# The recurrence's output summed in two parts, and half of the next operands made ahead of r

### What is the reference?

```python
def step(S, inp):
    qt, kt, vt, gt, bt = inp
    S = S * jnp.exp(gt)[..., :, None]
    u = (vt - jnp.einsum('bhk,bhkv->bhv', kt, S)) * bt[..., None]
    S = S + kt[..., None] * u[..., None, :]
    ot = jnp.einsum('bhk,bhkv->bhv', qt, S)
    return (S, ot)
...
o = kda_scan(q, k, v, g, beta)
go = (hidden_states @ Wga @ Wgb).reshape(B, T, H, D)
o = rmsnorm(o, o_norm_w) * jax.nn.sigmoid(go)
o = o.reshape(B, T, H * D) @ Wo
x = x + 0.5 * _L0_ffn_ref(_layernorm(x, axis=-1), ...)
x = x + _L0_attn_ref(_layernorm(x, axis=-1), ...)
...
```

### Which lines change?

The state's part of the output (odd chunks) is formed directly behind r, ahead of U's second half, and r itself moves to another PSUM bank. U's part of the output, all eight chunks, is formed behind level 0 of the next step; in the last step the even chunks are done ahead of U's second half and the odd ones at the end. The diagonal products of the next step move behind U's second half. VectorE makes the even chunks of both operands and of the next V ahead of r, the odd chunks behind the right side; level 0 no longer waits for the output, but for ScalarE's copy of U.

```diff
@@ -664,7 +664,7 @@
                 if l == 1:
 
                     act.wait_ge(diag_done, s)
-                    act.wait_ge(kq0_done, 3 * s)
+                    act.wait_ge(kq0_done, 4 * s)
                     tap(s, 0, qc, (0,))
                 if l == 2:
                     tap(s, 1, kc, (0,))
@@ -1038,30 +1038,27 @@
                     dve.wait_ge(kst_done, s)
                 nc.vector.tensor_tensor(KS, kc, rk, ALU.mult).then_inc(qk_done, 1)
 
-            def front_decayed(s):
-                dve.wait_ge(qk_done, s + 1)
-                dve.wait_ge(silu_done, 3 * s + 1)
-                dve.wait_ge(ab_done, s + 1)
-                if s > 0:
-                    dve.wait_ge(r_done, s)
-                nc.vector.tensor_tensor(KQ[:, 0, :], KS, ab, ALU.mult).then_inc(kq0_done, 1)
-                chunks = [ap.rearrange("p (b j t) -> p b j t", b=G, j=2) for ap in (KQ[:, 1, :], qc, D[0])]
-                for j in range(2):
+            def front_decayed(s, j):
+
+                if j == 0:
+                    dve.wait_ge(qk_done, s + 1)
+                    dve.wait_ge(silu_done, 3 * s + 1)
+                    dve.wait_ge(ab_done, s + 1)
+                for k, (src, decay) in enumerate(((KS, ab), (qc, D[0]))):
                     if j == 1 and s > 0:
-                        front_values(s)
-                        dve.wait_ge(o_done, s)
-                    new, q, decay = (ap[:, :, j, :] for ap in chunks)
-                    nc.vector.tensor_tensor(new, q, decay, ALU.mult).then_inc(kq0_done, 1)
-
-            def front_values(s):
+                        dve.wait_ge(r_done, 2 * (s - 1) + 1 + k)
+                    new, old, by = (ap.rearrange("p (b j t) -> p b j t", b=G, j=2)[:, :, j, :] for ap in (KQ[:, k, :], src, decay))
+                    nc.vector.tensor_tensor(new, old, by, ALU.mult).then_inc(kq0_done, 1)
+
+            def front_values(s, j):
+
                 dve.wait_ge(vt_done, s + 1)
                 if s > 0:
-                    dve.wait_ge(u_done, 2 * s)
-                for half in range(2):
-                    c = slice(4 * half, 4 * half + 4)
-                    beta = betaT[:, G * s:G * s + G, :].rearrange("p h i -> p (h i)")[:, c].unsqueeze(2).broadcast_to([P, 4, DH])
-                    nc.vector.tensor_tensor(V[:, c, :], pairs[1][:, 512 * half:512 * half + 512].rearrange("p (c d) -> p c d", c=4),
-                                            beta, ALU.mult).then_inc(bv_done, 1)
+                    dve.wait_ge(u_done, 2 * s - 1 + j)
+                beta = betaT[:, G * s:G * s + G, j].unsqueeze(2).broadcast_to([P, G, DH])
+                new, old = (ap.rearrange("p (b j d) -> p b j d", b=G, j=2)[:, :, j, :]
+                            for ap in (V.rearrange("p c d -> p (c d)"), pairs[1]))
+                nc.vector.tensor_tensor(new, old, beta, ALU.mult).then_inc(bv_done, 1)
 
             def front_diagonal(s):
                 dve.wait_ge(diag_done, s + 1)
@@ -1149,10 +1146,10 @@
                                           ).then_inc(x6_ev, 1)
 
             def back_right_side(s):
-                dve.wait_ge(r_done, s + 1)
+                dve.wait_ge(r_done, 2 * s + 1)
                 dve.wait_ge(bv_done, 2 * s + 2)
                 v1 = V[:, :, :].rearrange("p (b j) d -> p b j d", j=2)[:, :, 1, :]
-                nc.vector.tensor_tensor(v1, v1, bank[2].rearrange("p (b d) -> p b d", b=G), ALU.add).then_inc(r_ev, 1)
+                nc.vector.tensor_tensor(v1, v1, bank[1].rearrange("p (b d) -> p b d", b=G), ALU.add).then_inc(r_ev, 1)
 
             def finish_norm(s):
                 dve.wait_ge(ro_done, s + 1)
@@ -1172,7 +1169,8 @@
                 if j == 0:
                     front_softplus(0)
             front_norms(0)
-            front_decayed(0)
+            for j in range(2):
+                front_decayed(0, j)
             front_diagonal(0)
             for s in range(1, STEPS + 1):
                 for l in range(LEVELS):
@@ -1183,7 +1181,8 @@
                     if l == 0:
                         back_inverse(s - 1, 0)
                         if s == 1:
-                            front_values(0)
+                            for j in range(2):
+                                front_values(0, j)
                         if s > 1:
                             finish_norm(s - 2)
                     if l == 1 and s < STEPS:
@@ -1194,11 +1193,15 @@
                 back_inverse(s - 1, LEVELS - 1)
                 if s < STEPS:
                     front_norms(s)
-                back_right_side(s - 1)
+                    front_decayed(s, 0)
                 if s > 1:
                     finish_sum(s - 2)
                 if s < STEPS:
-                    front_decayed(s)
+                    front_values(s, 0)
+                back_right_side(s - 1)
+                if s < STEPS:
+                    front_decayed(s, 1)
+                    front_values(s, 1)
                     front_diagonal(s)
 
             dve.wait_ge(gate_done, STEPS)
@@ -1520,7 +1523,9 @@
             def back_level(s, l):
                 m = 1 << l
                 if l == 0:
-                    pe.wait_ge(kq0_done, 3 * s + 3)
+                    pe.wait_ge(kq0_done, 4 * s + 4)
+                    if s > 0:
+                        pe.wait_ge(u_ev, 2 * s)
                 else:
                     pe.wait_ge(upd_done, 7 * s + l)
                     pe.wait_ge(ks_done, 7 * s + l)
@@ -1593,6 +1598,21 @@
                     for c in range(CHUNKS):
                         last = mm(x6_ps[0:64, 64 * c:64 * c + 64], W6[64:128, c, :], Xf[64:128, c, 64:128], start=True, stop=True)
                     last.then_inc(xm_done, 1)
+
+            def output_product(c, from_state, start=False):
+
+                o = psB[:, PAIR + P * c:PAIR + P * c + P]
+                if from_state:
+                    return mm(o, S0[:, c // 2, :], KQ[:, 1, P * c:P * c + P], start=start, stop=False, skip_group_check=True)
+                return mm(o, U[:, c, :], Bf[:, c, :], start=start, stop=True, skip_group_check=True)
+
+            def output_rest(s):
+                pe.wait_ge(u_ev, 2 * s + 2)
+                for c in range(CHUNKS) if s + 1 < STEPS else (1, 3, 5, 7):
+                    last = output_product(c, False)
+                    if c == 3 and s == STEPS - 1:
+                        last.then_inc(o_half, 1)
+                last.then_inc(o_done, 1)
 
             def back_end(s):
                 front, finish = s + 1 < STEPS, 0 < s < STEPS - 1
@@ -1624,26 +1644,21 @@
                 pe.wait_ge(upd_done, 7 * s + 7)
                 for b in range(G):
                     t = slice(P * (2 * b + 1), P * (2 * b + 2))
-                    last = mm(bank[2][:, P * b:P * b + P], KQ[:, 0, t], S0[:, b, :], start=True, stop=True)
+                    last = mm(bank[1][:, P * b:P * b + P], KQ[:, 0, t], S0[:, b, :], start=True, stop=True)
                 last.then_inc(r_done, 1)
-                if front:
-                    front_diagonal(s + 1)
+                pe.wait_ge(bd_done, s + 1)
+                for c in (1, 3, 5, 7):
+                    last = output_product(c, True, start=(c % 4 == 1))
+                last.then_inc(r_done, 1)
+                if not front:
+                    for c in (0, 2, 4, 6):
+                        output_product(c, False)
                 pe.wait_ge(r_ev, s + 1)
                 for b in range(G):
                     last = mm(bank[0][:, P * b:P * b + P], Xf[:, 2 * b + 1, :], V[:, 2 * b + 1, :], start=True, stop=True)
                 last.then_inc(u_done, 1)
-                pe.wait_ge(bd_done, s + 1)
-                for c in (0, 2, 4, 6, 1, 3, 5, 7):
-                    if c == 1:
-                        pe.wait_ge(u_ev, 2 * s + 2)
-                    t = slice(P * c, P * c + P)
-                    to = slice(PAIR + P * c, PAIR + P * c + P)
-                    last = mm(psB[:, to], U[:, c, :], Bf[:, c, :], start=True, stop=(c % 2 == 0))
-                    if c % 2 == 1:
-                        last = mm(psB[:, to], S0[:, c // 2, :], KQ[:, 1, t], start=False, stop=True)
-                    if c == 3 and not front:
-                        last.then_inc(o_half, 1)
-                last.then_inc(o_done, 1)
+                if front:
+                    front_diagonal(s + 1)
 
             project(0, 0)
             project(0, 3)
@@ -1667,6 +1682,7 @@
                     if l > 1:
                         back_tx(s - 1, l - 1)
                     if l == 0 and not first:
+                        output_rest(s - 2)
                         pe.wait_ge(bv_done, 2 * s)
                         finish_squares(s - 2)
                     if not last_step:
@@ -1680,6 +1696,7 @@
                     if last_step and l > 4:
                         finish_out(s - 2, 2 * (l - 5) + 1)
                 back_end(s - 1)
+            output_rest(STEPS - 1)
 
             pe.wait_ge(xadd_done, STEPS - 1)
             for half in range(2):
```

### Where does the old version spend its time?

How to read it: one execution, slowest core, us unless ns; L and a number is a source line. 1 busy time by engine, 2 the same in 40 slices (tenths; PEclk the granted TensorE clock), 3 DMA queues, 4 the chain that set the end, 5 groups by cost and what they waited for, 6 DMA issues and landing times.

```text
span 436.2 us, 13494 instructions; the slowest of 8 cores (420.5 to 436.2 us)
## 1 busy us (share of the span) xinstructions
PE 357.0 (82%) x6056; PEld 291.3 (67%) x6056; DVE 223.8 (51%) x446; ACT 194.1 (45%) x370; POOL 115.4 (26%) x147
## 2 busy tenths in 40 slices
PE   4899879759789998797898879756797778799767
PEld 4888867538657867476776567535676567687667
DVE  0846224969983579951689832635521422311511
ACT  3613435976636357435286362120123486412631
POOL 0141022035337045461145351233640000000100
PEclk9988778858988899898999898785589999988989
DMA  7990007850000900000300001800000000000000
GB/s 221 309 330 23 2 0 174 308 195 3 5 4 2 279 14 4 3 3 2 98 3 5 3 2 28 311 2 6 5 1 2 0 2 0 2 0 0 2 0 14
DMA packets 6425, 25.78 MB, mean 59 GB/s; under 512 B 2384, under 2 KB 2912, under 8 KB 4960
## 3 DMA queue, kind: packets, MB, share of 16 engines
q1 hardware_dynamic: 6368, 24.92, 17.8%
HBM read 24.77 MB, written 0.15 MB: 57 GB/s over the span
## 4 chain that ended last, share of the span: by engine, by line
PE 54%; DVE 20%; ACT 16%; issue 5%; DMA 4%; SPq 2%; DVEq 0%
DVE arena L1020 7%; PE psB L1296 6%; PE psA L1722 6%; DVE arena L1112 4%; PE psA L1515 4%; DMA arena<-ent_wT_dram 4%; PE psB L1709 3%; PE psA L1441 2%; PE psA L1434 2%; PE psB L1545 2%; PE psA L1319 2%; PE psB L1537 2%; PE psB L1641 2%; PE psA L1503 2%; PE psB L1303 2%
## 5 line engine op out<-in xcount | busy, mean ns | idle before, releaser
L463 POOL TENSOR_TENSOR arena<-arena 128x512 f32<-128x512 f32 (+1 forms) x28 | 31.3, 1118 | 111.2 <-PE psB L1537 91.7
L1020 DVE SCALAR_TENSOR_TENSOR arena<-psA,par,arena 128x255 f32<-128x255 f32 (+2 forms) x120 | 47.8, 472 | 0.0
L1112 DVE TENSOR_TENSOR arena<-arena 128x1024 f32<-128x1024 f32 (+1 forms) x28 | 43.6, 1558 | 0.1
L1427 PE MATMUL psA<-hT,slots 128*128 128x256 f32 x160 | 40.3, 396 | 1.4 <-DVE arena L1020 1.4
L1427 PEld LDWEIGHTS psA<-hT,slots 128*128 128x128 f32 x160 | 29.4, 193 | 5.6 <-DVE arena L1020 1.7
L728 ACT ACTIVATE arena<-psB 128x128 f32<-128x128 f32 (+2 forms) x24 | 8.3, 347 | 44.7 <-PE psB L1562 34.5
L1537 PE MATMUL psB<-arena 128*32 128x32 f32 x1280 | 17.8, 208 | 10.2 <-issue 4.1
L1537 PEld LDWEIGHTS psB<-arena 128*32 128x32 f32 x1280 | 14.9, 119 | 16.6 <-issue 8.4
L1562 PEld LDWEIGHTS psB<-arena 32*32 32x32 f32 x1024 | 11.5, 114 | 17.5 <-DVE arena L1088 10.3
L877 DVE SCALAR_TENSOR_TENSOR hT<-psB,bias,rstd 128x128 f32<-128x128 f32 x32 | 9.6, 346 | 26.3 <-ACT rstd L557 26.2
L623 ACT ACTIVATE arena<-psA,par 128x256 f32<-128x256 f32 x40 | 16.6, 469 | 12.4 <-PE psA L1427 12.2
(11 more groups left out here) (231 smaller groups left out, 798.5 us busy)
## 6 DMA issues: line engine op xcount, KB each, us to landing
slots<-head_w_dram SPq DMA_DIRECT2D x4, 2048.0 KB, 13.8
arena<-ent_pw_dram SPq DMA_DIRECT2D x2, 1024.0 KB, 12.1
arena<-ent_wT_dram SPq DMA_DIRECT2D x2, 1024.0 KB, 14.2
arena<-beta_rows SPq DMA_DIRECT2D x4, 512.0 KB, 6.0
wo_slot<-wo_dram SPq DMA_DIRECT2D x4, 512.0 KB, 6.1
slots<-w_gu_dram SPq DMA_DIRECT2D x1, 2048.0 KB, 12.9
w_at<-w_at_dram SPq DMA_DIRECT2D x1, 1280.0 KB, 16.0
arena<-path_w_dram SPq DMA_DIRECT2D x2, 512.0 KB, 14.2
```

Of the source, the lines that this page charges most:

```text
L463: nc.gpsimd.tensor_tensor(ks, ks, dsel.broadcast_to(list(ks.shape)), ALU.mult).then_inc(ks_done, 1)
L1020: ins = nc.vector.scalar_tensor_tensor(y[:, shift:], src[:, 0:T - shift], w, y[:, shift:], ALU.mult, ALU.add)
L1112: nc.vector.tensor_tensor(kp, kp, dm, ALU.mult).then_inc(upd_done, 1)
L1427: last = mm(of_head(dst, g), slot[:, off + DH * k:off + DH * k + DH], hT[:, k, :], start=(k == 0), stop=(k == KT - 1))
```

### What were the times without the change?

| | us |
|---|---|
| median of three runs | 438.9 (436.58 to 442.85) |
| the profiled execution, slowest core | 437.95 |
| its span | 436.2 |
| TensorE busy | 357.0 (82%) |
| VectorE busy | 223.8 (51%) |
| ScalarE busy | 194.1 (45%) |
| GpSimd busy | 115.4 (26%) |

### What did the forecast say?

TensorE's in-order queue, with the engine whose result it awaits, was taken to bound the stretch. A 0.2 us loss in each of three steps and no net change in the last summed to +0.5 us: 439.4 us, between 435.0 and 443.5.

### What happened to the run time?

Slower: a run takes 0.74% more time than it did.

| | kernel before | changed kernel |
|---|---|---|
| median of 20 runs, us | 439.09 | 441.77 |
| lowest, us | 435.51 | 439.42 |
| profiled execution, its span, us | 437.95, 436.2 | 444.04, 442.3 |

The ratio is 1.0074, with a 95% interval of 1.0045 to 1.0103: the change makes the kernel about 3.2 us slower (0.0074 x 439). Medians are over all runs, and the ratios leave disturbed runs out, so a ratio can differ from that of the medians.

The account below looks back on a forecast made before the run.

Parts of the forecast that it names:

- the gain at level 0: In a seam, the next step's level 0 starts at 3.8 us from r, 2.8 us earlier; claimed to be given back at once.
- the square exposed: Behind level 0, TensorE waits for ScalarE's 1.03 us square with nothing else queued; squares' sums start at 7.5, not 7.31.
- The price of a seam: Later start of the squares' sums behind r: 0.2 us lost in each of three steps.
- the eight products with U behind level 0: TensorE's output products after level 0 (0.7 us): 8 x 0.22 = 1.8 us, so the output is whole at about 6.4.
- The last step was to be neutral: Without a next level 0, U's odd half starts about 0.8 us later, four products fewer follow (0.9): no net change.
- One seam was taken for all three: The stretch from r at 208.78, called the third step's, gave a 0.2 us loss, counted in each of three steps.
- level 0's follow-up on VectorE and GpSimd holds level 1: In three steps this, not the squares, holds level 1; the 2.8 us stay, 431 us; no separate chance given.
- the clock falls behind the new wait: Lower granted clock behind TensorE's wait for the square, about 2.5 us a step, 446 us; no separate chance given.

### Why was the prediction right in its direction and short in its size?

A seam is the stretch between two of the four steps, counted here from ScalarE's copy of the state to its logarithm of the output's squares; r, what the odd chunks' keys read of the state, starts 0.65 us behind that copy.

The prediction said 439.4 us, half a microsecond slower; measured are 3.2 us slower, a ratio of 1.0074 (1.0045 to 1.0103), inside its range. That is owed to the width of the range and to parts that cancel more than to the sum: the largest loss was not in it, and neither was a gain of 1 to 4 us in the last step.

**The main cause is a stop in the first seam that the prediction did not have.** The change lets TensorE reach level 0 of the next step 2.7 us sooner, and in the first seam it runs out of instructions there: all eight cores stop behind the 150th pass from r, for 1.7 to 4.8 us, and the seam takes 19.3 us in one profile and 16.4 in another, against 11.7 before. The stop stands behind the same 150 passes in the kernel before, which comes there 7 us behind r and stopped for more than half a microsecond on two of eight cores only. On the slowest core, where the stop begins at 150.06 us, the data queue takes 96.2% of the DMA engines' time from 144 to 152 us, mostly with the fourth step's head weights, and the next block of instructions comes at 152.4, near their end. With that load cut from 2048 to 64 KB the block came 3.0 to 3.4 us behind r instead of 4.3 to 7.4, the stop shrank to 1.2 us or less, and the seam to some 14 us. The kernel's time bears it out: over the cores with a mean granted clock of 0.88 or more, the median span was 431.5 us with the change and 427.1 without it, and with the load cut in both kernels 426.0 and 426.3. (The ratio of the changed kernel with that cut, 0.989, rests on two runs; the medians of all its runs and those of the kernel before are 440.88 and 440.32.)

**That the gain at level 0 is given back** was right. The prediction let level 0 start 3.8 us behind r and the output be whole at 6.4, with the square exposed; in the third seam level 0 starts at 3.88, the square at 6.65, and TensorE waits 1.16 us for it. A mechanism seen in the profile of before, and in its order of waits, held to 0.3 us.

**The price of a seam was set too low.** The prediction had 0.2 us for each seam. It is 0.43: 12.13 against 11.70 us where TensorE does not stop and the clock is at its full level. The term that was mis-sized is the eight products with U behind level 0, put at 1.8 us: from their start to the square's 2.09 pass. With U's output put back ahead of level 0 and all else kept, a seam takes 11.35 us, below the kernel before, and the kernel 433.7 us where the changed one took 444.9. That old place also shortened the first seam, to 14.9 us, though seven cores still stopped there.

**The last step was to be neutral, and nearly is.** The even products stand ahead of U's second half, which starts 0.84 us later, and four products fewer stand behind it. The first square starts 5.27 us behind r instead of 4.98, but the second 5.77 instead of 5.87, and the products with the output's weights (`wo_s`) that follow 10.45 instead of 10.61: a gain of 0.16 us, on every core. Core 7, the kernel before, where the last r starts at 329.95, and then the changed kernel:

```profile
340.56 3.69 PE L1695 MATMUL psA<-arena,wo_s 128*128 128x256 f32 x16 [1.34 <-DVE arena L1210]
```

```profile
331.36 1.16 PE L1647 MATMUL psB<-arena 128*128 128x128 f32 x8 [0.69 <-ACT arena L753]
...
341.81 3.69 PE L1712 MATMUL psA<-arena,wo_s 128*128 128x256 f32 x16 [1.33 <-DVE arena L1213]
```

**One seam was taken for all three.** The prediction read the second seam (calling it the third step's), where no core stopped in level 0 in any profile, and multiplied by three; a stop of TensorE for want of instructions was at nothing in its sum. That is the step that failed. The fixed terms, 3 x 0.43 - 0.16, make 1.1 us; the first seam's stop adds the rest and more.

**The rivals.** That level 0's follow-up on VectorE and GpSimd holds level 1 (431 us) did not come: level 1 starts right behind the squares' sums, at 294.33 in the third seam. That the clock falls behind the new wait (446 us) did not come either: where the clock was at its full level it stayed there through the second and third seam, wait and all. It fell on several cores in the stop of the first seam. The changed kernel's core 3 in ten-microsecond windows (the window and its length, busy time and instructions of TensorE, its weight loads, VectorE, ScalarE and GpSimd, then the granted clock, DMA share and GB/s):

```profile
140.00:150.00 10.00, 9.41 (x177) 8.47 (x175) 6.41 (x10) 4.03 (x6) 0.00 (x0) 0.76 0.96 272
150.00:160.00 10.00, 4.08 (x24) 3.70 (x19) 4.27 (x4) 1.02 (x1) 3.48 (x2) 0.60 0.26 44
160.00:170.00 10.00, 10.00 (x138) 6.24 (x142) 3.02 (x3) 5.40 (x8) 2.62 (x2) 0.81 0.01 3
```

In the window of the stop (4.76 us) it is 0.60, and the eight products behind it take 3.78 us; behind a stop of 2.53 us on another core they took 2.05.

**What stays open.** The seams and the last step add up to more than 3.2 us: by the second of the two profiles 4.7 + 2 x 0.43 - 0.16 = 5.4. A part comes back in the last step, where the clock returned sooner (37.7 us from the logarithm to the next copy in the second profile, 35.0 in the first, 38.8 before); that leaves 4.3 by the second profile, beside the 4.4 us by which the cores at a clock of 0.88 or more were slower. Why the clock returned sooner isn't shown. In the 20 runs behind the 3.2 us, 154 of the changed kernel's 160 cores had a mean clock below 0.88, and those of the kernel before are not on record there; so what the clock adds to or hides of these 3.2 us stays open, though at equal clock the change costs 4 to 6 us. Of the 11 us that the output's old place gives, the seams explain 3.0 (1.5 + 2 x 0.78); on the cores at 0.88 or more it gives 7.0 (424.5 against 431.5 us), and the rest isn't separated from the clock that each core was granted. The wait of 1.16 us is worth 3.0 us on those cores: with the load cut 426.0 us with the wait and 423.0 without it. In the ratios to the kernel before, 0.989 and 0.991, it doesn't show; their intervals are some 0.02 wide.

### What carries over to other kernels?

Work moved from ahead of a stage to behind it is free only if what depends on it has something to hide behind; here a square of 1.02 us lost its cover and each seam ended 0.43 us later, although level 0 began 2.7 us sooner. A stage that begins sooner also meets its instructions sooner: where many short passes stand together and a large load is under way, look for idle time labelled issue, count the passes to it in both kernels, and look at the instruction queue ahead of it. Read every repetition of a stretch, on every core: the three seams had the same code, and in the changed kernel only the first had the stop, while the kernel before had it in the first on three cores and in the third on one.

### What did the runs show of the hardware?

Instructions can come late. In the first seam a block came on the instruction queue 2.2 to 3.2 us before TensorE went on, both beside the load and without it, and 48 transfers made 0.79 MB, some 16 KB each. The Trainium skill, "Runtime: NRT & Kernel Launch", section on instruction fetch mechanics, says that an engine's sequencer streams its program in blocks of 16 KiB, 256 instructions, over a DMA queue of its own, and that crossing a block is mostly hidden; the size agrees with these 16 KB. At most of the 48 blocks the trace agrees that the crossing is hidden (on core 3 of the changed kernel no other idle time labelled issue passes 0.7 us, but for the waits of 1.16 us for the square); in the first seam it is not, with 1.7 to 4.8 us beside a 2048 KB load and 0.5 to 1.2 us with that load cut.

The granted clock had whole stretches at 0.81 on some cores and not on others, in kernels with the change and without it; at 0.81 two passes of the squares' sums started 1.05 us apart, at the full level 0.86. In the last step it fell to 0.50 in all kernels, 3 to 6 us behind the logarithm, and returned after about 20 us on six cores of the changed kernel's profile and 27 us on two. Core 3 and then core 5 there, ten microseconds that begin some 24 us behind the logarithm of each, in the columns used above:

```profile
318.00:328.00 10.00, 10.00 (x154) 8.00 (x147) 3.39 (x8) 1.38 (x4) 6.38 (x13) 0.60 0.01 2
```

```profile
315.00:325.00 10.00, 10.00 (x145) 8.01 (x145) 3.70 (x7) 2.37 (x6) 6.58 (x12) 0.99 0.01 2
```

Core 5 then copies the transposed keys 34.6 us behind its logarithm, core 3 38.2 us: 3.5 us between two cores with the same work, as much as the whole effect that was measured.
